# Nine of tile 0's embedding fields by one-hot products instead of gathers

## The diff under test

For tile 0 the nine fields of 1,000 rows are no longer gathered. Their tables are loaded whole, 8 neighbouring rows to a partition of 125. TensorE spreads each field's indices over 125 partitions, VectorE compares them with the row numbers in 8 instructions and so makes one-hot matrices, and TensorE multiplies these by the tables, 8 products of 16 columns per field, all into one bank; ScalarE copies the result into `emb`. Tiles 1 to 3 are gathered as before. The identity is loaded earlier, the placing products share four banks instead of seven, their results are taken in four steps, and the turned tile has 128 rows instead of 123.

```diff
-        ext = sb("ext", [P, D, TURNED])
+        ext = sb("ext", [P, D, P])
...
             sp.dma_start(ids[:, :, :], A["ids"].rearrange("(t p) f -> p t f", p=P)).then_inc(s_ids, 16)
+            sp.dma_start(ident[:, :], A["ident"]).then_inc(s_ident, 16)
...
-            sp.dma_start(ident[:, :], A["ident"]).then_inc(s_ident, 16)
+            for n, f in enumerate(look):
+                sp.dma_start(look_tbl[:, n, :, :], A[f"tbl_{f}"].rearrange("(p s) d -> p s d", s=LOOK_S)).then_inc(s_look_tbl, 16)
             sp.dma_start(wt1_ctx[:, :], A["wt1_ctx"]).then_inc(s_ctx_in, 16)
...
                 for f in range(NF):
+                    if gathered(t, f, f + 1) == 0:
+                        continue
                     nc.gpsimd.indirect_dma_start(
...
+            for n, fields in enumerate(look_banks):
+                act.wait_ge(s_look_ids, NL1)
+                nc.scalar.copy(look_ids[:, 4 * n:4 * n + len(fields), :],
+                               ps_look_ids[n][0:LOOK_P, 0:len(fields) * TILE].rearrange("p (n b) -> p n b", b=TILE),
+                               ).then_inc(s_look_ids_sb, 1)
             act.wait_ge(s_w0_sum, 1)
...
+            act.wait_ge(s_look, 1)
+            for n, f in enumerate(look):
+                nc.scalar.copy(emb[:, 0, f * D:(f + 1) * D], ps_look[:, n * D:(n + 1) * D]).then_inc(s_look_emb, 1)
+            act.wait_ge(s_look_emb, NL1)
             act.wait_ge(s_placed, 2 * KT)
-            for k in range(KT):
-                r = R if k else ROWS0
-                nc.scalar.copy(wr[0:r, k, :], ps_place[k][0:r, 0:O]).then_inc(s_wr_a, 1)
+            for n, ps in enumerate(ps_place):
+                k0, k1 = 2 * n, min(2 * n + 2, KT)
+                nc.scalar.copy(wr[:, k0:k1, :], ps[:, 0:k1 - k0, 0, :]).then_inc(s_wr_a, 1)
...
+            dve.wait_ge(s_look_ids_sb, len(look_banks))
+            dve.wait_ge(s_ids_f, 2)
+            for n in range(LOOK_S):
+                nc.vector.tensor_scalar(look_hot[:, n, :, :], look_ids[:, :, :], float(n), look_first_f[:, :],
+                                        ALU.subtract, ALU.is_equal).then_inc(s_look_hot, 1)
             dve.wait_ge(s_w0, 16 * 2)
...
-                        last = nc.tensor.transpose(ps[0:TURNED, d * TILE:(d + 1) * TILE], ext[:, b * 4 + d, :], ident[:, :])
+                        last = nc.tensor.transpose(ps[:, d * TILE:(d + 1) * TILE], ext[:, b * 4 + d, :], ident[:, :])
...
+            for n, f in enumerate(look):
+                nc.tensor.matmul(ps_look_ids[n // 4][0:LOOK_P, n % 4 * TILE:(n % 4 + 1) * TILE],
+                                 ids_f[:, f:f + 1].to_broadcast([P, LOOK_P]), ident[:, :],
+                                 start=True, stop=True).then_inc(s_look_ids, 1)
             pe.wait_ge(s_sel, 16 * 4)
...
+            pe.wait_ge(s_look_ids_sb, len(look_banks))
+            pe.wait_ge(s_look_tbl, 16 * NL1)
+            for i in range(LOOK_S):
+                pe.wait_ge(s_look_hot, i + 1)
+                for n in range(NL1):
+                    last = nc.tensor.matmul(ps_look[:, n * D:(n + 1) * D], look_hot[:, i, n, :], look_tbl[:, n, i, :],
+                                            start=(i == 0 and n == 0), stop=(i == LOOK_S - 1 and n == NL1 - 1))
+            last.then_inc(s_look, 1)
             pe.wait_ge(s_from_ctx, M1)
             pe.wait_ge(s_w0_lo, 1)
```

More of the change, by code:

```diff
@@ L53 @@
 CH = GS * CHUNKS
+SMALL = 1000
+LOOK_S = 8
+LOOK_P = SMALL // LOOK_S
 def tiles_of(i):
@@ L115, in windows, with gathered @@
             return bass.AP(ap.tensor, ap.offset + offset, [ap.ap[0]] + [list(d) for d in dims])
+        look = [f for f in range(NF) if A[f"tbl_{f}"].shape[0] == SMALL]
+        NL1 = len(look)
+        look_banks = [look[n:n + 4] for n in range(0, NL1, 4)]
+        def gathered(t, f0, f1):
+            return sum(1 for f in range(f0, f1) if t or f not in look)
         ident = sb("ident", [P, P])
@@ L141, in cin_tower @@
         diag = [sb(f"diag{p}", [P, SUB, BB, MX]) for p in range(2)]
-        z_sb = [sb(f"z_sb{p}", [P, MX, TILE]) for p in range(2)]
+        z_all = sb("z_sb", [P, 2, MX, TILE])
+        z_sb = [z_all[:, p] for p in range(2)]
+        look_tbl = sb("look_tbl", [LOOK_P, NL1, LOOK_S, D])
+        look_first = sb("look_first", [LOOK_P, 1], I32)
+        look_first_f = sb("look_first_f", [LOOK_P, 1])
+        ids_f = sb("ids_f", [P, NF])
+        look_ids = sb("look_ids", [LOOK_P, NL1, TILE])
         r2_sb = sb("r2_sb", [P, TILE])
@@ L154, in cin_tower @@
         w0_mirror = spare[:, KT * O:2 * KT * O]
+        look_hot = z_all[:, :, :, :].rearrange("p a m b -> p (a m b)")[0:LOOK_P, 0:LOOK_S * NL1 * TILE].rearrange(
+            "p (s n b) -> p s n b", s=LOOK_S, b=TILE)
         w0_parts = sb("w0_parts", [P, KT, 2, O], F32R)
@@ L163, in cin_tower @@
         ps_left = bank[6:8]
-        ps_place = bank[0:7]
+        ps_place = [bank[n][0:R, :].rearrange("r (k h o) -> r k h o", k=2, o=O) for n in range(4)]
+        ps_look_ids = bank[4:7]
+        ps_look = bank[4]
         ps_onehot = bank[7]
@@ L177, in cin_tower @@
         s_ids = sem("s_ids")
+        s_look_tbl = sem("s_look_tbl")
+        s_look_first = sem("s_look_first")
+        s_ids_f = sem("s_ids_f")
+        s_look_ids = sem("s_look_ids")
+        s_look_ids_sb = sem("s_look_ids_sb")
+        s_look_hot = sem("s_look_hot")
+        s_look = sem("s_look")
+        s_look_emb = sem("s_look_emb")
         s_sel = sem("s_sel")
@@ L198, in cin_tower @@
         s_ext = sem("s_ext")
+        s_ext_rest = sem("s_ext_rest")
         s_turn = sem("s_turn")
@@ L275, in _ @@
         def _(pool):
+            nc.gpsimd.iota(look_first[:, :], pattern=[[0, 1]], base=0, channel_multiplier=LOOK_S).then_inc(s_look_first, 1)
             pool.wait_ge(s_ids, 16)
@@ L299, in extend @@
                 for f0, f1, there in ((0, EARLY, s_gather_early[t]), (EARLY, NF, s_gather[t])):
-                    act.wait_ge(there, 16 * (f1 - f0))
+                    act.wait_ge(there, 16 * gathered(t, f0, f1))
                     nc.scalar.copy(thrice[:, :, :, f0:f1], fields[:, :, f0:f1].unsqueeze(1).to_broadcast([P, 3, D, f1 - f0]),
@@ L462, in meet @@
                     last.then_inc(s_place, 1)
+            dve.wait_ge(s_ids, 16)
+            nc.vector.tensor_copy(ids_f[:, :], ids[:, 0, :]).then_inc(s_ids_f, 1)
+            dve.wait_ge(s_look_first, 1)
+            nc.vector.tensor_copy(look_first_f[:, :], look_first[:, :]).then_inc(s_ids_f, 1)
+            nc.vector.memset(ext[:, :, TURNED:P], 0.0).then_inc(s_ext_rest, 1)
             dve.wait_ge(s_ident, 16)
@@ L485, in _ @@
             dve.wait_ge(s_placed, 2 * KT)
[L486 to L489, removed]
+            for n, ps in enumerate(ps_place):
+                k0, k1 = 2 * n, min(2 * n + 2, KT)
+                dve.wait_ge(s_wr_a, n + 1)
+                nc.vector.tensor_tensor(wr[:, k0:k1, :], wr[:, k0:k1, :], ps[:, 0:k1 - k0, 1, :], ALU.add).then_inc(s_wr_d, 1)
             take_turned_d(0)
@@ L594, in output @@
                 last.then_inc(s_y, 1)
+            pe.wait_ge(s_ident, 16)
+            pe.wait_ge(s_ids_f, 2)
+            for n, f in enumerate(look):
+                nc.tensor.matmul(ps_look_ids[n // 4][0:LOOK_P, n % 4 * TILE:(n % 4 + 1) * TILE],
+                                 ids_f[:, f:f + 1].to_broadcast([P, LOOK_P]), ident[:, :],
+                                 start=True, stop=True).then_inc(s_look_ids, 1)
             pe.wait_ge(s_sel, 16 * 4)
@@ L611, in _ @@
                 for k in range(KT):
-                    rows = ROWS0 if k == 0 else R
-                    last = nc.tensor.matmul(ps_place[k][0:rows, 0:2 * O], place[e % 3][0:r, k * R:k * R + rows],
+                    last = nc.tensor.matmul(ps_place[k // 2][:, k % 2].rearrange("r h o -> r (h o)"),
+                                            place[e % 3][0:r, k * R:(k + 1) * R],
                                             w0_parts[0:r, k2, :, :].rearrange("p h o -> p (h o)"),
-                                            start=(e == 0), stop=(e == 2 * KT - 1))
+                                            start=(e == 0 and k % 2 == 0),
+                                            stop=(e == 2 * KT - 1 and (k % 2 == 1 or k == KT - 1)))
                 last.then_inc(s_placed, 1)
             pe.wait_ge(s_ident, 16)
+            pe.wait_ge(s_ext_rest, 1)
             pe.wait_ge(s_ones, 2)
-            pe.wait_ge(s_wr_d, KT)
+            pe.wait_ge(s_wr_d, len(ps_place))
             turn_tile(0)
```

## The program it belongs to

```python
e = jnp.stack([tbl_0[ids[:, 0]], ..., tbl_38[ids[:, 38]]], axis=1)   # (512, 39, 16)
X0 = Xi = e
for W in (W0, W1):                       # (39*39, 128), (39*128, 128)
    z = jnp.einsum('bmd,bnd->bdmn', X0, Xi).reshape(B, D, -1)
    Xi = jnp.einsum('bdp,po->bod', z, W)
    res.append(Xi)
z = jnp.sum(jnp.concatenate(res, axis=1), axis=-1)
h = jnp.concatenate([z, dense_ctx], axis=1)
h = jnp.maximum(h @ W_top1 + b_top1, 0.0)
h = jnp.maximum(h @ W_top2 + b_top2, 0.0)
y = h @ W_top3
```

## Baseline

| What | us |
|---|---|
| Time, median of 3 runs (lowest to highest) | 303.46 (303.31 to 303.71) |
| Profiled execution, its own time | 303.41 |
| Span of the profiled execution | 301.5 |
| TensorE busy (line 542 alone) | 238.9 (95.2) |
| VectorE busy | 118.6 |
| ScalarE busy | 90.8 |
| GpSimd busy, 156 gathers of 953 ns on the mean | 148.8 |
| VectorE, one product of 117x1024 float32 (line 425) | 1.213 |
| ScalarE, one copy of 117x512 float32 (line 314) | 0.590 |

### Profiler output for the unedited kernel

The page is one execution under the profiler, slowest core; times in us unless marked ns, Lnnn a source line. Parts: engine busy times, 40 slices in busy tenths (PEclk is TensorE's granted clock), DMA queues, the critical chain, the costliest instruction groups (busy, mean ns, idle before and its releaser), DMA issues.

```text
span 301.5 us, 4273 instructions
## 1 busy us (share of the span) xinstructions
PE 238.9 (79%) x1730; PEld 215.2 (71%) x1730; DVE 118.6 (39%) x173; ACT 90.8 (30%) x153; POOL 148.8 (49%) x160
## 2 busy tenths in 40 slices
PE   0889200429996199999959899999698999998997
PEld 0378100429895199989959789998688899997796
DVE  0849200115775035586123475261434474230200
ACT  1300103200246114431351434223533422223503
POOL 4777777777777777777777777730000000000000
PEclk9999755557999579999998999999799999999999
DMA  6830000047774026777002776600067661000000
GB/s 197 366 91 9 7 7 8 7 145 215 226 222 120 7 57 210 220 221 225 7 7 66 231 217 215 201 4 2 0 197 225 202 222 50 2 0 2 0 0 2
DMA packets 22085, 33.23 MB, mean 110 GB/s; under 512 B 5626, under 2 KB 8250, under 8 KB 21938
## 3 DMA queue, kind: packets, MB, share of 16 engines
q1 hardware_dynamic: 17074, 31.67, 31.6%
q0 software_dynamic: 4992, 1.29, 4.7%
HBM read 6.10 MB, written 0.00 MB: 20 GB/s over the span
## 4 chain that ended last, share of the span: by engine, by line
PE 59%; POOL 25%; issue 9%; ACT 5%; DMA 1%
PE bank L542 28%; POOL emb L281 25%; PE bank L568 11%; PE bank L558 9%; PE bank L529 3%; ACT ext L301 3%; PE bank L585 2%; ACT z_sb L325 2%; PE bank L550 1%; PE bank L578 1%; PE bank L577 1%; DMA emb<-in_tbl,ids 1%; DMA ids<-in_ids 1%; PE bank L663 1%; PE bank L592 1%
## 5 line engine op out<-in xcount | busy, mean ns | idle before, releaser
L281 POOL DMA_INDIRECT emb<-in_tbl,ids x156 | 148.6, 953 | 50.0 <-issue 47.2
L542 PE MATMUL bank<-wr,right 117*128 117x128 f32 x768 | 95.2, 279 | 0.7 <-DVE right L425 0.7
L542 PEld LDWEIGHTS bank<-wr,right 117*128 117x128 f32 x768 | 92.4, 196 | 2.9 <-DVE right L425 1.0
L425 DVE TENSOR_TENSOR right<-right,bank 117x1024 f32<-117x1024 f32 x48 | 57.7, 1213 | 21.0 <-DMA right<-turned 20.9
L325 ACT COPY z_sb<-bank 128x320 f32<-128x320 f32 x64 | 40.5, 725 | 61.9 <-PE bank L558 61.2
L435 DVE TENSOR_TENSOR diag<-bank,own 128x312 f32<-128x312 f32 x64 | 26.4, 474 | 63.5 <-PE bank L550 63.5
L529 PE MATMUL bank<-ident,ext 128*123 128x128 f32 x64 | 13.6, 398 | 39.1 <-ACT ext L303 39.1
L529 PEld LDWEIGHTS bank<-ident,ext 128*123 128x123 f32 x64 | 12.5, 295 | 39.7 <-issue 39.7
L558 PE MATMUL bank<-diag,x_sb 128*128 128x320 f32 x128 | 40.0, 436 | 0.9 <-issue 0.7
L568 PEld LDWEIGHTS bank<-z_sb,w 128*128 128x128 f32 x312 | 37.5, 192 | 2.7 <-ACT z_sb L325 0.6
L568 PE MATMUL bank<-z_sb,w 128*128 128x128 f32 x312 | 39.1, 278 | 0.4 <-ACT z_sb L325 0.4
(11 more groups left out here) (52 smaller groups left out, 94.5 us busy)
## 6 DMA issues: line engine op xcount, KB each, us to landing
right<-turned SPq DMA_DIRECT2D x96, 234.0 KB
left<-turned SPq DMA_DIRECT2D x48, 78.0 KB
emb<-in_tbl,ids POOLq DMA_INDIRECT x156, 2.4
w<-in_w SPq DMA_DIRECT2D x1, 2496.0 KB, 9.3
wt<-in_wt SPq DMA_DIRECT2D x2, 512.0 KB
right<-in_w SPq DMA_DIRECT2D x1, 448.0 KB, 3.1
right<-in_w_mirror SPq DMA_DIRECT2D x1, 448.0 KB, 4.2
ids<-in_ids SPq DMA_DIRECT2D x1, 78.0 KB, 2.2
```

What stands on the lines that cost most here:

```text
L281: nc.gpsimd.indirect_dma_start(out=emb[:, t % NE, f * D:(f + 1) * D], out_offset=None, in_=A[f"tbl_{f}"], in_offset=bass.IndirectOffsetOnA ...
L425: nc.vector.tensor_tensor(right[rc % NR][0:R], right[rc % NR][0:R], ps_left[q % 2][0:R, :].unsqueeze(1).to_broadcast([R, 2, COLS]), ALU.mu ...
L542: last = nc.tensor.matmul(x[:, j * O:(j + 1) * O], prod[:, j * P:(j + 1) * P], wr[0:r, k, :], start=(k == 0 and j == 0), stop=(k == KT - 1 ...
```

## Expected

The prediction took GpSimd's serial gathers as the bound: nine fewer gain 11.2 us, of which TensorE, free at about 94, leaves about 10, with the lookup not delaying tile 0's turn. It gave 293.5 us, range 291.5 to 300.

## Measured

New time over old: 1.042, so slower.

The changed kernel takes 315.84 us (median of 4 runs, 314.56 to 317.54) against 303.58 before: 1.042 times as long, 95% interval 1.037 to 1.047. The profiled execution took 315.37 us with a span of 313.5.

What follows compares the result with a forecast made beforehand.

Steps and rivals of the forecast that it cites:

- the forecast 11.2: Tile 0's gathers: nine fewer at 1.25 us each land tile 1's last gather 11.2 us earlier, at about 92.
- The lookup's start: TensorE's prologue: with the later context inputs, the lookup was put at about 21 to 35 us.
- The term that was mis-sized: Lookup on TensorE: 144 instructions, with load-and-product pairs at 0.12 us each, estimated at 10 to 17 us.
- The strongest rival: Lookup on TensorE: a short product cannot hide its load, 0.214 us a pair at either clock level; no chance given.
- other side: Lookup at twice the time per instruction, 30 us or more; tile 0's turn about 70, kernel 308 us; slower 0.13.
- second step: Tile 1's turn: gathers and TensorE meet almost together, TensorE free at about 94; about 10 us gained of 11.2.
- main sum: Prologue to tile 1: lookup to 35, placing to 49, copies to 55, tile 0's turn 55.5, TensorE free at 94.
- the forecast 55.5: Tile 0's turn on TensorE: stays near 55.5 us, its start before the change, despite the added lookup.

## Afterwards

### Why the prediction was wrong

**The main cause.** The lookup takes 30.9 us on TensorE, all of it on the path that sets the end, where the forecast had 10 to 17. TensorE runs it at the lower of its two clock levels. With only 9 of the 72 lookup products left, and all else of the change in place, the kernel took 292.89 us against 303.79 for the kernel before; the whole change took 315.84.

**What held.** The gathers do set tile 1's turn in the kernel before, and nine fewer do bring them forward, by 10.1 us of the forecast 11.2: with 9 of 72 products the last gather of tile 1 landed at 92.9 (102.98 before) and the turn began at 94.09 (104.15 before). The forecast had 92 and 93. The lookup's start was right too, 22.3 us against 21, although the context inputs it stands behind came 6.3 us later than before: nine table loads are issued ahead of them. The placing products behind the lookup took 15.0 us, as before.

**The term that was mis-sized.** The forecast priced a pair of load and product at 0.12 us, read from a row of layer 1 at 77 us, and the lookup's 144 instructions at 10 to 17 us; 144 times 0.12 is 17.3, and no row gives the lower end. They took 0.214 us each. The row was read at a granted clock of 1.00 after some 7 us of dense products with 128 columns; the lookup has 16 columns per product. Two runs show that the clock makes the difference:

- With the lookup placed behind the placing products, the granted clock stood at 1.00 when it began, and its first pairs started 0.11 to 0.13 us apart. Half a microsecond later the granted clock was 0.50, although TensorE was never idle; the pairs went on at 0.213 us, the lookup took 30.5 us and the kernel 314.46.
- With the same 144 loads, each followed by 128 moving columns instead of 16, the granted clock rose from 0.50 to 1.00 after 6 us of lookup. The pairs went at 0.213 us before that and at 0.112 us behind it; the lookup took 19.2 us for eight times the columns, and the kernel 303.95 in its one run.

At neither level did the width make a difference to a pair: 0.213 us with 16 columns and with 128 at the lower one, 0.11 with either at the higher one (with 16 in the first pairs alone, before the clock fell). So 0.12 us was close to the price at 2.4 GHz (144 times 0.112 is 16.1, inside the forecast's 10 to 17), and what the forecast had wrong was the level that the lookup keeps. The strongest rival, a load of 0.214 us at either level that a short product can't hide, falls with the first pairs of the lookup placed behind the placing products. The Trainium skill, page "TensorE: Matmul & The Clock Gate", section "LDWEIGHTS (loading the stationary operand)", says that a load's time goes with the columns of the stationary operand. No run here changed those columns in the lookup; that the pace at one level did not follow the moving columns (0.213 us with 16 and with 128) fits it.

The forecast named this outcome as its other side: the lookup at twice the pace per instruction, tile 0's turn at 70, tile 1's at 109, 308 us in all, and gave slower 0.13. The lookup came out so (30.9 us, tile 0's turn at 72.9). The rest of that sum was 8 us short: tile 1's turn came at 117.59, 4 us of it for the wait that the second step below tells of. In the forecast's main sum two additions are 1 us off (35 and 15 give 50 for the end of placing, not 49; 55.5 and 39.5 give 95 for TensorE, not 94); that changes nothing here.

The trace before held the warning (a stretch from and to, its us, then busy us and instructions of TensorE's products and loads, VectorE, ScalarE and GpSimd, granted clock, DMA share, GB/s):

```profile
8.80:16.10 7.30, 7.19 (x8) 2.49 (x8) 5.58 (x9) 2.91 (x5) 5.78 (x6) 1.00 0.98 400
16.80:20.00 3.20, 3.17 (x15) 3.18 (x16) 1.21 (x2) 0.00 (x0) 2.29 (x4) 1.00 0.13 15
20.00:24.00 4.00, 4.00 (x34) 4.00 (x33) 3.74 (x5) 0.00 (x0) 3.09 (x4) 1.00 0.09 8
```

In the prologue the context products took 7.19 us for 8 instructions of 512 columns, 0.9 us each, where an instruction of 320 columns takes 0.31 us in later groups. The placing products ran 15 in 3.2 us at first and 34 in 4.0 us afterwards. The granted clock of the prologue reads 1.00 in that trace all the same.

**The second step that failed.** The forecast let tile 1's turn start as soon as its gathers had landed and TensorE was free, at about 94. But ScalarE copies the tile into ext behind its copy of the third group's layer-1 result, so the copies begin only when TensorE has ended that group. In the changed kernel TensorE was idle from 113.6 to 117.6 for them, 4 us. Before the change 2.8 us of these copies were done during the wait for the last gathers, and that hid them:

```profile
95.50 2.78 ACT L301 COPY ext<-emb 128x1536 f32<-128x1536 f32 x1 [0.25 <-DMA emb<-in_tbl,ids]
...
103.00 0.76 ACT L301 COPY ext<-emb 128x336 f32<-128x336 f32 x1 [4.72 <-DMA emb<-in_tbl,ids]
```

With the 128-column lookup tile 0's turn was at 59.55, four microseconds later than before the change; TensorE ended the third group at about 100.2, waited 4 us for the copies, and turned tile 1 at 104.21, 0.06 us from where it was before: 303.95 us. So even the forecast 55.5 for tile 0's turn would have given about 95 + 4 = 99 for tile 1's, an estimate from these rows, and half the gain. Starting the copies 1.8 us earlier, ahead of that layer-1 copy, brought tile 1's turn from 117.59 to 115.78, so these copies are what it waited for. The kernel took 313.99 then, a difference of 1.85 us that lies within the spread of the runs.

**The account.** The lookup's 30.9 us and the context inputs' 6.3 push the placing products from 16.83 to 53.06 (the sum is 1 us more, of which the placing products had spent 0.8 waiting for ScalarE before). Of these 36.2 us the wait for tile 0's gathers had covered about half, and tile 0's turn moves by 17.4. Ahead of tile 1's turn 9.2 us of idle TensorE become 4, and tile 0's three groups take some 1 us more, so tile 1's turn moves by 13.4. The rest of the span is 1.4 us shorter, all of it between the turns of tiles 1 and 2 (51.40 us, 52.77 before). From tile 1's turn on the granted clock was 0.50 for 5.2 us before the change and for 3.4 us after it; that this makes the difference was not tried. That makes the 12 us of the span, and 12.3 of the time.

### What to carry to other kernels

Work moved to an engine because it "idles" there is priced at the clock that this work itself keeps: read the pace of a pair from a long stretch of equally short products (the first few may run at the level that the work ahead of them left), or take it at both clock levels and look whether the verdict turns. When a wait is taken away, look what was done under it; here 2.8 us of ScalarE's copies came out from under the gathers and took back part of what the gathers gave.

### What was not expected of the hardware

TensorE's granted clock can fall while TensorE is busy without a gap: with the lookup placed behind the placing products it went from 1.00 to 0.50 half a microsecond after the start of its 144 instructions, which move 16 columns each, and back to 1.00 only at 77.0, 7.6 us behind the last of them, during the turn of a tile. And a granted clock of 1.00 is not to be believed ahead of a trace's first record of it. In the changed kernel that record begins at 56.6, during the placing products (16 instructions between 53 and 56 us, 33 between 56 and 60). The column reads 1.00 over the lookup ahead of it, while the pairs take 0.214 us; in the kernels with 9 lookup products and with 128 moving columns it reads 0.50 over the context products, which take the same 7.19 us (columns as in the stretches above):

```profile
15.20:22.30 7.10, 7.10 (x8) 2.48 (x8) 5.18 (x7) 2.98 (x4) 5.88 (x5) 0.50 0.98 402
22.30:26.20 3.90, 3.90 (x20) 3.89 (x19) 0.00 (x0) 0.69 (x1) 2.98 (x4) 0.50 0.22 33
```

These are the stretches of the kernel with one of eight lookup products, the second one its lookup: 18 instructions at 0.50, their starts 0.213 us apart, the same pace as in the whole change.
